# A gated mixture of experts beside a selective scan: every expert for every token, or each expert for the tokens routed to it

## The edit

The gate of all chunks runs first (slots 3 to 79: all layer norms, transposes and gates). From it TensorE and VectorE work out a place for each token in its two experts' lists, in blocks of 256 rows of one expert each; 39 blocks are always done, which is the most that can occur. The hidden rows are computed token by row (HA, HB, slots 88 to 385) and scattered twice into a list in DRAM by indirect DMA. Then each block (slots 391 to 815) loads its 256 rows, transposes them (RT), multiplies them by its expert's weights, which an indirect DMA brings in (EX), and stores the product. At the end two rows are gathered per token by indirect DMA and added, with their weights, by VectorE. To make room `u_pad`, `sp_t` and `ytmp` lose their second buffer, and `dd` and `dBu` one of theirs. Normed chunks go to DRAM and are loaded back; the partial sums of 6 of the 8 chunks also go through DRAM.

```diff
-P_U, P_CV, P_DL, P_V, P_SI, P_H, P_SO, P_EX = 0, 2, 4, 6, 8, 12, 16, 18
+P_U, P_CV, P_DL, P_V, P_SI, P_H, P_SO = 0, 2, 4, 6, 8, 12, 16
+BLK = 256
+NBK = (2 * TC * NCH + E * (BLK - 1)) // BLK
+NZ = 2 * E + 2 * (E - 1)
...
-        ex = [("EX", s, 2 * e + h, i, P_EX + 2 * e + h, 8)
-              for e in range(E) for h in range(2) for i in range(4)]
...
+    for c in range(1, NCH):
+        for i in range(4):
+            put(T_X + 10 * (c - 1) + 1.2 * i, ("XT", c, i, 0, None, 3))
+    for c in range(NCH):
+        put(T_X + 10 * (c - 1) + 6.1, ("GT", c, 0, 0, None, 4))
+    put(T_X + 10 * (NCH - 1) + 4.1, ("RK", 0, 0, 0, None, 3))
+    hid = []
+    for c in range(NCH):
+        hid += [(k, c, i, h, P_H + 2 * h + (k == "HB"), 8)
+                for h in range(2) for i in range(4) for k in ("HA", "HB")]
+    spread(hid, T_H0, T_HID)
+    ex = []
+    for j in range(NBK):
+        ex += [("RT", j, t, 0, None, 3) for t in range(2)]
+        ex += [("EX", j, t, h, (EXD, j, h), 8) for h in range(2) for t in range(2)]
+    spread(ex, T_HID + 6, T_EX)
...
+T_X, T_H0, T_HID, T_EX = 3, 88, 385, 815
...
+POOL_EV += [(gslot(("HB", c, i, 1)) + 3, ("scat", c, i)) for c in range(NCH) for i in range(4)]
+POOL_EV += [(100 + 17 * p, ("wex", p)) for p in range(2 * E)]
+POOL_EV += [(gslot(("RK", 0, 0, 0)) + 3 + k // 4, ("zf", k)) for k in range(NZ)]
+POOL_EV += [(t - 6, ("gath", n)) for n, t in enumerate(CSLOT)]
...
+                    elif kind == "EX":
+                        if c:
+                            need(sc, "ACT", s_or[a], 16 * c)
+                        ins = sc.activation(orow[:, a, 512 * b:512 * (b + 1)], ps, AF.Copy)
...
-                        o = acc[:, b, 512 * h:512 * (h + 1)]
-                        ins = v.scalar_tensor_tensor(o, ps, wgate[:, b, e:e + 1], o,
-                                                     ALU.mult, ALU.add)
...
+                def combine(n):
+                    f, i = COMB[n]
+                    T = 4 * f + i
+                    v.wait_ge(s_rg[n % 2], 32 * (n // 2 + 1))
...
+                    link(v.scalar_tensor_tensor(o, rb[:, 2 * (n % 2), :], gw[:, 0, T:T + 1], o,
+                                                ALU.mult, ALU.add))
+                    v.scalar_tensor_tensor(o, rb[:, 2 * (n % 2) + 1, :], gw[:, 1, T:T + 1], o,
+                                           ALU.mult, ALU.add).then_inc(s_cmb, 1)
...
+                def scatter(c, i):
...
+                    need(gp_, "POOL", s_vev, V_IDX[GI[("HB", c, i, 1)]] + 1)
+                    T = 4 * c + i
+                    for k in range(2):
+                        gp_.indirect_dma_start(hrow_h, at(idx[:, k, T:T + 1]), hid[:, i, :], None
+                                               ).then_inc(s_sc[i], 16)
+
+                def zero_fill(k):
+
+                    need(gp_, "POOL", s_tab, 1)
+                    need(gp_, "POOL", s_zt, 1)
+                    if k >= 4:
+                        need(gp_, "POOL", s_zf[k % 4], 16 * (k // 4))
+                    gp_.indirect_dma_start(hrow_h, at(zi[:, k:k + 1]), ztile, None
+                                           ).then_inc(s_zf[k % 4], 16)
+
+                def expert_in(p):
+                    _, j, h = PIECES[p]
...
+                    ring_free(gp_, "POOL", p)
+                    gp_.indirect_dma_start(
+                        ring[:, p % RING, :, :].rearrange("p k f -> p (k f)"), None, wexb_h,
+                        at(wi[:, h, j:j + 1])).then_inc(s_w["sw"][p % RING], 16)
+
+                def gather(n):
+                    f, i = COMB[n]
+                    T = 4 * f + i
+                    for r in range(2):
+                        need(gp_, "POOL", s_or[r], 16 * NBK)
+                    if n >= 2:
+                        gp_.wait_ge(s_cmb, n - 1)
+                    for k in range(2):
+                        gp_.indirect_dma_start(rb[:, 2 * (n % 2) + k, :], None, orow_h,
+                                               at(idx[:, k, T:T + 1])).then_inc(s_rg[n % 2], 16)
```

More of the change, by code:

```diff
@@ L25, with put, spread, proj @@
 TAIL = 12
-P_U, P_CV, P_DL, P_V, P_SI, P_H, P_SO, P_EX = 0, 2, 4, 6, 8, 12, 16, 18
-N_CAST = 34
+P_U, P_CV, P_DL, P_V, P_SI, P_H, P_SO = 0, 2, 4, 6, 8, 12, 16
+N_CAST = 18
+LOOK = 4
+NT = 4 * NCH
+BLK = 256
+NBK = (2 * TC * NCH + E * (BLK - 1)) // BLK
+NZ = 2 * E + 2 * (E - 1)
+EXD = "ex"
+ONE_STAGE = (6, 7)
 def build_plan():
     groups = []
[L37 to L42, removed]
+    def put(pos, it):
+        groups.append((pos,) + it[:5])
+    def spread(seq, t0, t1):
+        total = float(sum(it[5] for it in seq))
+        done = 0
+        for it in seq:
+            put(t0 + (t1 - t0) * done / total, it)
+            done += it[5]
+    def proj(c):
+        out = [("U", c, m, 0, P_U + m // 4, 8) for m in range(8)]
         out += [("BP", c, 0, 0, None, 8)]
-        return out
[L46 to L50, removed]
+        out += [("CV", c, m, 0, P_CV + m // 4, 9) for m in range(8)]
+        out += [("DL", c, m, 0, P_DL + m // 4, 8) for m in range(8)]
+        return out
     t = -40
-    for it in proj_a(0) + conv(0) + delta(0):
-        add(t, *it[:5])
+    for it in [("XT", 0, i, 0, None, 3) for i in range(4)] + proj(0):
+        put(t, it)
         t += 1
@@ L87 @@
     PE_AT.setdefault(_t, []).append(_g)
-    if _k in ACT_KINDS or (_k in ("SI", "H") and _b == 0):
+    if _k in ACT_KINDS or (_k == "SI" and _b == 0):
         A_IDX[_g] = len(A_IDX)
@@ L92, with gate_partner @@
     if _p is not None:
-        if not PIECES or PIECES[-1] != _p:
+        if _p in PIECES[-LOOK:]:
+            _n = len(PIECES) - 1 - PIECES[::-1].index(_p)
+        else:
+            _n = len(PIECES)
             PIECES.append(_p)
             LASTG.append(_g)
[L96 to L99, removed]
+        LASTG[_n] = _g
+        PIECE_OF[_g] = _n
+def gate_partner(g):
+    k, c, a, b = GROUPS[g][:4]
+    if k == "SI":
+        return GI[("SI", c, a, 1)]
+    if k == "HA":
+        return GI[("HB", c, a, b)]
+    return g
+TANH_G = [g for g in range(len(GROUPS)) if GROUPS[g][0] in ("CV", "V", "HA")
+          or (GROUPS[g][0] == "SI" and GROUPS[g][3] == 0)]
 TANH_N = {g: n for n, g in enumerate(TANH_G)}
 NTH = 3
-NDD = 3
+NDD = 2
+NDB = 3
 def gslot(key):
     return GROUPS[GI[key]][5]
[L110 to L117, removed]
+XLOADS = [("S", 0, i, -54 + i) for i in range(4)] + [("N", 0, i, -48 + i) for i in range(4)]
+for _c in range(1, NCH):
+    _t = gslot(("XT", _c, 0, 0))
+    XLOADS += [("S", _c, i, _t - 10 + i) for i in range(4)]
+    XLOADS += [("N", _c, i, _t - 3 + i) for i in range(4)]
 XQ = {(u, c, i): q for q, (u, c, i, t) in enumerate(XLOADS)}
@@ L166 @@
     _SP.append((128 * (_c + 1) + LAGY + 5, ("out", _c)))
+    _SP.append((gslot(("XT", _c, 3, 0)) + 3, ("xst", _c)))
+    if _c:
+        _SP.append((max(gslot(("SI", _c - 1, 7, 1)), gslot(("XT", _c, 3, 0)) + 3) + 1, ("xrl", _c)))
+    _SP.append((max(gslot(("HB", _c - 2, 3, 1)) if _c >= 2 else -60,
+                    gslot(("GT", NCH - 1, 0, 0)) + 2) + 1, ("xfl", _c)))
+_SP.append((gslot(("XT", NCH - 1, 3, 0)) + 1, ("cst", 0)))
+for _q in range(2 * NBK):
+    _t = gslot(("RT", _q // 2, _q % 2, 0))
+    _SP.append((max(T_HID + 5, gslot(("RT", _q // 2 - 2, 1, 0)) + 1 if _q >= 4 else 0), ("rows", _q)))
+    _SP.append((gslot(("EX", _q // 2, _q % 2, 1)) + 2, ("orow", _q)))
+for _n, _t in enumerate(CSLOT):
+    if _n in PTQ:
+        _SP.append((_t - 6, ("pt", _n)))
+        _SP.append((_t + 4, ("po", _n)))
 for _G in range(8 * NCH):
@@ L176 @@
 SP_EV = table(_SP)
+C_LT, C_KK, C_TR, C_JJ = 0, 128, 144, 208
+C_PK = C_JJ + NBK
+N_CST = C_PK + 16
 def _pk(w):
@@ L198, in pack_inputs @@
         pieces[P_SO + h] = _pk(wso[:, 512 * h:512 * (h + 1)])
-        for e in range(E):
-            pieces[P_EX + 2 * e + h] = _pk(ww2[e][:, 512 * h:512 * (h + 1)])
+        for ab in range(2):
+            o = 1024 * ab + 512 * h
+            pieces[P_H + 2 * h + ab] = _pk(ww1[:, o:o + 512])
     for q in range(4):
[L202 to L205, removed]
+        pieces[P_SI + q] = np.concatenate(
+            [_pk(wsi[:, ab * 1024 + 128 * m:ab * 1024 + 128 * (m + 1)])
+             for m in (2 * q, 2 * q + 1) for ab in range(2)], axis=2)
     ws = np.zeros((N_CAST, 128, 8, 512), f)
@@ L209, in pack_inputs @@
     out["wstream"] = ws
+    out["wex"] = np.ascontiguousarray(np.stack(
+        [_pk(ww2[e][:, 512 * h:512 * (h + 1)]) for e in range(E) for h in range(2)]))
+    cst = np.zeros((128, N_CST), f)
+    cst[:, C_LT:C_LT + 128] = np.triu(np.ones((128, 128), f), 1)
+    cst[:, C_KK:C_KK + 16] = BLK * np.arange(16)
+    cst[:, C_TR:C_TR + 64] = np.tril(np.ones((8, 8), f)).reshape(1, 64)
+    cst[:, C_JJ:C_JJ + NBK] = np.arange(NBK)
+    cst[:, C_PK:C_PK + 16] = np.arange(128)[:, None] + 128 * np.arange(16)[None, :]
+    out["cst"] = cst
     order = [16 * g + 4 * nq + nn for g in range(8) for nn in range(4) for nq in range(4)]
@@ L329, in build @@
         s_cm = sem("s_cm")
```

(53 more changed lines are left out.)

440 lines of the change are left out of this document (336 added, 104 removed).

## The computation

```python
# mamba (per core 2 x 2048 tokens, D = 1024, 16 states)
u, v = split(xn @ in_proj.T); delta = softplus(u @ delta_proj.T)
B = u @ b_proj.T;             uc = silu(causal_conv4(u))
h[t] = exp(delta * A) * h[t-1] + (delta * uc) * B      # D x 16 states
y = (h . c_param) * silu(v)
# ffn, 8 experts, top 2
shared = swiglu(xn @ w_shared_in) @ w_shared_out
probs = softmax(xn @ w_gate + bias);  top_val, top_idx = top_k(probs, 2)
hid = swiglu(xn @ w1_shared)                           # one hidden vector for all experts
routed = sum over e of wdense[:, e] * (hid @ w2[e])    # wdense is 0 but for the top 2
```

## Baseline

| | |
|---|---|
| time, three runs | 2540.9, 2547.0, 2770.8 us |
| profiled execution | 2535.59 us, span of its slowest core 2534.1 us |
| busy TensorE matmuls | 2181.9 us (86%) |
| busy VectorE | 2048.1 us (81%) |
| busy GpSimd | 1269.2 us (50%) |
| busy ScalarE | 1037.7 us (41%) |
| moved by DMA | 510.46 MB, 201 GB/s on average |

### Profiler output for the unedited kernel

The page is one execution under the profiler, slowest core; times in us unless marked ns, Lnnn a source line. Parts: engine busy times, 40 slices in busy tenths (PEclk is TensorE's granted clock), DMA queues, the critical chain, the costliest instruction groups (busy, mean ns, idle before and its releaser), DMA issues.

```text
span 2534.1 us, 38105 instructions; the slowest of 8 cores (2519.1 to 2534.1 us)
## 1 busy us (share of the span) xinstructions
PE 2181.9 (86%) x10688; PEld 942.7 (37%) x10688; DVE 2048.1 (81%) x2521; ACT 1037.7 (41%) x1589; POOL 1269.2 (50%) x1127
## 2 busy tenths in 40 slices
PE   0566788799899889899899989998899999998997
PEld 0222333343343334343343434343343443443342
DVE  3126668698798979898798978798798987899998
ACT  0332433344443454443534444443534444444432
POOL 0024435555456445554546545564456545565564
PEclk9988898899999999999999999999999999999999
DMA  5799999988565765667466765667666675656561
GB/s 123 200 217 231 232 224 231 200 254 280 162 211 183 232 203 186 203 212 220 160 216 210 223 211 174 215 192 215 195 216 195 225 220 155 206 180 203 172 199 70
DMA packets 122899, 510.46 MB, mean 201 GB/s; under 512 B 16450, under 2 KB 17730, under 8 KB 83394
## 3 DMA queue, kind: packets, MB, share of 16 engines
q1 hardware_dynamic: 117652, 473.14, 60.0%
q0 software_dynamic: 5040, 34.88, 8.6%
HBM read 472.59 MB, written 70.25 MB: 214 GB/s over the span
## 4 chain that ended last, share of the span: by engine, by line
PE 64%; DMA 12%; DVE 9%; issue 7%; ACT 4%; SPq 2%; POOL 1%; DVEq 0%; ACTq 0%; POOLq 0%
PE pw L449 35%; PE pw L442 10%; PE pw L392 5%; DMA ddscr<-dd 4%; PE pw L408 4%; PE pw L428 4%; DMA wsb<-ring 4%; DVE hsc L755 3%; DMA xt<-x 3%; PE py L461 3%; PE pw L416 2%; DVE acc L665 1%; DMA acc<-brow 1%; ACT xn_fm L491 1%; ACT pdA L559 1%
## 5 line engine op out<-in xcount | busy, mean ns | idle before, releaser
L799 POOL TENSOR_TENSOR dBu<-rep,bb 128x512 bf16<-128x512 bf16 x1024 | 1179.0, 1155 | 894.2 <-DVE hsc L755 882.2
L449 PE MATMUL pw<-ring,mid 128*128 128x512 bf16 x4608 | 1070.1, 389 | 124.4 <-DVE acc L665 53.1
L559 ACT ACTIVATE pdA<-rep,A_sb 128x512 f32<-128x512 bf16 x1024 | 702.5, 689 | 955.0 <-DVE hsc L755 954.3
L755 DVE TENSOR_TENSOR_SCAN hsc<-pdA,st,dBu 128x512 bf16<-128x512 f32 x768 | 977.3, 1275 | 112.0 <-ACT pdA L559 110.9
L449 PEld LDWEIGHTS pw<-ring,mid 128*128 128x128 bf16 x4608 | 443.8, 99 | 692.3 <-issue 222.3
L442 PE MATMUL pw<-xn_fm,ring 128*128 128x512 bf16 x2048 | 474.1, 389 | 43.6 <-DVE th L642 26.2
L755 DVE TENSOR_TENSOR_SCAN hsc<-pdA,dBu 128x512 bf16<-128x512 f32 x256 | 310.4, 1215 | 101.0 <-ACT pdA L559 51.1
L665 DVE SCALAR_TENSOR_TENSOR acc<-pw,wgate,acc 128x512 f32<-128x512 f32 x512 | 371.4, 730 | 6.6 <-PE pw L449 6.4
L442 PEld LDWEIGHTS pw<-xn_fm,ring 128*128 128x128 bf16 x2048 | 198.4, 100 | 298.1 <-issue 93.2
L515 ACT ACTIVATE th<-pw 128x512 f32<-128x512 f32 x256 | 152.4, 595 | 236.9 <-PE pw L442 139.9
L782 POOL DMA_DIRECT2D ring<-wstream x32 | 18.6, 582 | 271.1 <-PE pw L392 113.1
(11 more groups left out here) (79 smaller groups left out, 915.3 us busy)
## 6 DMA issues: line engine op xcount, KB each, us to landing
ring<-wsb SPq DMA_DIRECT2D x240, 1024.0 KB, 6.2
rep<-ddscr SPq DMA_DIRECT2D x256, 256.0 KB, 8.2
ring<-wstream POOLq DMA_DIRECT2D x32, 1024.0 KB, 13.2
xt<-x SPq DMA_DIRECT2D x64, 512.0 KB, 8.6
wsb<-ring SPq DMA_DIRECT2D x32, 1024.0 KB, 14.9
bb<-bscr SPq DMA_DIRECT2D x256, 128.0 KB, 8.3
acc<-x SPq DMA_DIRECT2D x8, 2048.0 KB, 10.1
ddscr<-dd SPq DMA_DIRECT2D x64, 256.0 KB, 3.6
```

The lines of the kernel that those rows point to most:

```text
L449: ins = t.matmul(ps, mid[:, k, 128 * b:128 * (b + 1)], w[:, k, :], start=(k == 0), stop=(k == 7))
L559: sc.activation(pdA[:, j % 2, :], rep[:, G % 2, n % 4, 0, :], AF.Exp, scale=A_sb[:, G % 8, n:n + 1]).then_inc(s_da, 1)
L755: v.tensor_tensor_scan(hsc[:, n, :], pdA[:, j % 2, :], dBu[:, j % 4, :], init, ALU.mult, ALU.add).then_inc(s_scan, 1)
L799: gp_.tensor_tensor(dBu[:, j % 4, :], rep[:, G % 2, n % 4, 1, :], bb[:, G % 2, n // 4, :], ALU.mult).then_inc(s_dbu, 1)
```

## Expected

The prediction took TensorE to bound the kernel, with VectorE close behind. Its terms, 195 us ahead, then 340, 595, 830 and 415 us for the slots and 20 behind, summed to 2395 us, with a range of 2240 to 2570.

## Measured

The edit cost 2.4% of the run time.

The changed kernel takes 2603.9 us (median of 4 runs) against 2543.9 us; the ratio is 1.024, with a 95% interval from 1.020 to 1.028. It is slower, where 2395 us was forecast.

What follows compares the result with a forecast made beforehand.

Steps and rivals of the forecast that it cites:

- the two ends: Before the first slot and after the last: 195 us ahead and 20 us behind, added to the slots' times.
- TensorE bounds the kernel, and its work falls by about 600 us: Whole kernel: TensorE busy 2066 of 2280 us; the experts' matmuls with transposes fall from 950 us to 341.
- 195 us ahead of the first slot, then about 340 us for 88 slots: Front: scan starts at about 195 us; slots 0 to 88, with 56 x loads through two buffers, take about 340 us.
- The hidden layer and the blocks run at 2.0 and 1.93 us a slot: Middle: slots 88 to 385 take 595 us with waits; the blocks to 815, 430 slots, take 830 us.
- Combining costs VectorE 90 us, and the last slots run at 2.0: End: 64 combining steps cost VectorE an estimated 90 us; the last 209 slots take 415 us.
- The slower ending: GpSimd's indirect transfers delay drive tiles: front 450 us, other slots 2.15, kernel 2670 us; slower by over 2% given 0.17.

## Review

### Why the prediction was wrong

The main cause of the measured loss is the front. To have all gates before the first hidden row, the changed kernel reads x twice in the first 90 slots, through two buffers, while the scan's engines wait in order: these slots take 374 us where the kernel before takes 256, and the first slot starts 17 us later. With the second reading and its statistics left out (chunks 1 to 7 normed by chunk 0's) the kernel took 2516.7 us, 0.9% less than the kernel before. So that reading costs 88 us, with 41 us of VectorE's busy time, and the whole loss is 60.

The forecast had priced this front, and nearly rightly. It missed by what it put behind it. Its stages add up to 2395 us and those measured to 2583 (mean of the cores): 72 us more in the hidden layer, 48 in the blocks, 59 in the combining, 24 in the front, and 16 less at the two ends.

Around it stands a balance. With five of eight experts left out of the kernel before, evenly and with nothing added, it took 2223.9 us. That is about the changed kernel's arithmetic, worth 318 us in place. The routing and its order cost about 371 us on top: 215 before slot 128, 55 in the hidden layer and the blocks, 101 in the last 208 slots.

Step by step:

- *TensorE bounds the kernel, and its work falls by about 600 us.* The experts' part was counted rightly: with the transposes of their rows it takes 355 us of TensorE's time where it took an estimated 950. The busy time as a whole fell by only 487 us, since the other matmuls took some 109 us more; that fits the granted clock, which was 0.66 in the front and 0.69 at the end. And 178 of the 487 lay in the last stage, where VectorE is busy 451 of 473 us, and 50 ahead of slot 128, where everything waits. Only in the middle, 687 slots, could they count, and there 146 us came back (597 + 967 to 550 + 868).
- *195 us ahead of the first slot, then about 340 us for 88 slots.* The 195 us were read from a later drive tile: the scan of the kernel before starts at 170 us. That the changed one starts at 187 makes the term nearly right by luck. The front's mechanism was right, and 364 us were measured. In slots 80 to 89 the zero fills stand four to a slot on GpSimd, and the scan makes one tile per 6.1 us. Spreading the fills one to a slot saved 28 us there and cost 13 in slots 90 to 128, 15 us on balance.
- *The hidden layer and the blocks run at 2.0 and 1.93 us a slot.* This step failed: slots 88 to 385 took 667 us and not 595, the blocks 878 and not 830. The engines' loads were right (TensorE 1.74 us a slot in slots 128 to 391 and 1.73 in the blocks, where 1.8 was put), but the waits were not: the forecast put about a tenth on top, as the kernel before has it (2.27 us against 2.06). Of the 72 us, 48 lie in slots 88 to 128 alone, which take 128 us or 3.2 a slot. In 120 us of these (slots 90 to 128 on the slowest core) VectorE waited 37 us for decay tiles and 19 for drive tiles; what made them late was not tested, nor what the buffers given up for the change cost; one reading of x did not change it (118 us for slots 90 to 128 with and without). In the blocks the forecast put nothing for the stores of the products: ScalarE waited 109 us for them, with the decay tiles behind it, and with four buffers instead of two the stage fell from 868 to 824 us, nearly the whole miss, and the kernel came to 1.012 of the kernel before. The transfers were not priced either: the DMA share rose from 0.65 to 0.87 with weights by table, rows and products. Seven of eight expert matmuls left out on top of the four buffers moved the stage only to 796 us; with the weights' fetch cut to an eighth as well it fell to 712.
- *Combining costs VectorE 90 us, and the last slots run at 2.0.* The term was mis-sized: the 64 steps took 149 us, and the stage 474 us instead of 415. The first step of a pair took 3.3 us on average where the second takes 1.3 to 1.4, because it waits for GpSimd's drive tiles to end. With products of one input the step's own work fell to 0.73 us, but it was still held, and the stage fell to 444 us.
- *The slower ending, by 236 indirect transfers at 2 to 3 us each on GpSimd.* The sign came true, not the price. An indirect transfer costs GpSimd 0.98 us and a gap of 0.27, whether its rows have 2 or 8 KB; outside the burst of zero fills the scan's wait for drive tiles is small (7.7 us in the blocks). GpSimd's tiles cost time by another path, which the forecast did not have: VectorE's steps are held until they have ended.

The four single edits (one reading of x, spread fills, four buffers, shorter combining) save about 88, 15, 40 and 30 us; whether they add up was not tried.

### What to carry to other kernels

When work is taken from one engine, count it by stage: the time comes back only in stages where that engine ends last, and work moved to the front or the end of a schedule meets other limits there. Order that the algorithm newly needs (all gates before the first hidden row) can cost its latency where engines run in order, here 88 us and more; price its loads as a chain through its buffers, and put a DMA share beside each stage. Before a VectorE step is placed beside GpSimd's tensor work, look whether both read SBUF: here such a step took as long as two or three of GpSimd's tiles did.

### What the runs showed that was not expected

A VectorE step of 1.28 us became 3.5 us behind two or three drive tiles that GpSimd had queued, and 6.08 us once; all but three of GpSimd's 1024 tiles kept their 1.16 us. A gather's two issues (1.25 us each) put GpSimd behind by as much, so that its tiles then run back to back just when the combining comes.

The same hold meets a far smaller step. After each 16 tiles of the scan VectorE copies its state, 16 elements with one input:

```profile
L759 DVE CAST st<-hsc 128x16 f32<-128x16 bf16 x64 | 19.7, 308 | 6.6
L1057 DVE CAST st<-hsc 128x16 f32<-128x16 bf16 x64 | 61.3, 957 | 7.0 <-DVE hsc L1053 0.5
```

The first line is of the kernel before, the second of the changed one. The copy takes 0.18 us by itself, but in the changed kernel 24 of the 64 took 0.4 to 3.5 us, and 18 of these ended 0.03 to 0.04 us after a drive tile; in the kernel before 4 took over 0.25 us. That is 42 us more of VectorE's time, and all eight cores show it (56 to 67 us against 16 to 21); what it cost in the end was not tried.

Leaving out 1092 matmuls in a stage where TensorE was busy 89% moved it by 28 of 824 us: two resources above 0.88 at once, TensorE and the DMA engines, and the second takes over as soon as the first is relieved.

The granted clock of TensorE went down where its work thinned out: 0.66 in the front and 0.69 at the end, against 0.88 and 0.97 before, between its levels of 1.2 and 2.4 GHz. At the end VectorE set the pace, and in the front everything waited; no run tried what the lower clock cost there.
